# Prefix-pooled attention with a stencil ahead of it: natural layout, triangular products on TensorE, half of the vertical stencils on GpSimd

## The diff under test

Nearly every function is rewritten; what stays is the mathematics.

- **Tiles.** A tile is now 126 output rows and its two neighbour rows, so that a tile has its own borders. There are 32 such tiles and a 33rd with the last 32 rows of both batches. Tiles of the two batches alternate pairwise (17 pairs); a group holds two tiles of each batch. x1 stays in SBUF as rows (`X1`).
- **Stencil.** Rows stay on partitions: `stencil` on PE is one 128x512 product of `tri` with the tile. POOL adds left and right neighbours of every pair (`left_right`). `evict` on DVE adds the square and that sum. For the seven pairs in `ASIDE` PE does nothing: two more loads bring the tile shifted up and down by a row (`near`), POOL adds them (`above_below`), ACT writes a factor of x into PSUM (`factor_of_x`), and DVE does three operations instead of two.
- **Scores.** `turn` transposes x1 (four per tile), taking every fourth feature, because W1 is loaded in whole rows; `w1_product` stays; `scores` is one column per tile.
- **Prefix.** No scans. ACT scales an upper-triangular mask by exp(score) (`weights`), and `pooled` on PE multiplies that matrix with the tile's x1. Row 0 of a tile carries the running sum: row 0 of the product is copied into row 0 of the batch's next tile by ACT or DVE (`carry`). Denominators are small products (`lengths`) with sums that POOL keeps up (`sums`); `factors` inverts them.
- **Output.** One DVE operation scales and adds (`output`); stores are of 126 rows.
- **Start.** Four wide products of ones (`warm`) stand in PE's stream among small products that spread zX, zY, zR, v, b1 and the tokens over partitions; these inputs now come as single rows on ACT's queue. The choice of path (`decision`) is worked out ahead of the first `evict`; DVE and ACT branch once, near the end.

The core of the diff:

```diff
+R = P - 2
+ORDER = (0, 2, 1, 3)
+ASIDE = (3, 5, 7, 9, 11, 13, 15)
...
+        def home(p):
+            return U if p in (1, 3) else xps
...
+                if p in ASIDE:
+                    m = aside(p)
+                    if m > 2:
+                        sp.wait_ge(s_ud, m - 2)
+                    for h, i in enumerate(tiles_of(p)):
+                        n, r = place(i)
+                        for q in range(2):
+                            at = r - 2 + 2 * q
+                            sp.dma_start(near[:, m % 2, q, h, :], x[n, at:at + P, :]).then_inc(s_near[m % 2], 16)
...
-            sp.dma_start(W1s[:, :, :], W1.rearrange("(c p) a -> p c a", p=P)).then_inc(s_w, 16)
...
+            sp.dma_start(W1s[:, :, :], W1.rearrange("(p c) a -> p c a", c=DC)).then_inc(s_w, 16)
...
+            def factor_of_x(p):
+                n = kind(p)
+                for h in range(2):
+                    x_there(act, p, h)
+                act.wait_ge(s_ev, gone(p))
+                act.wait_ge(s_tri, 2)
+                nc.scalar.activation(home(p)[:, :, :], xin[:, p % XS, :, :], ACT.Identity,
+                                     bias=cdia[:, n:n + 1], scale=nzR[:, n:n + 1]).then_inc(s_u, 1)
...
+                for m in range(GB):
+                    i = in_order(GB * k + m)
+                    nc.scalar.activation(M4[:, k % 2, i - GB * k, :], maskT[:, 0, :], ACT.Copy, scale=e[:, i:i + 1]).then_inc(s_M, 1)
...
+                pool.tensor_tensor(to[:, :, 0:D:D - 1], src[:, :, 1:D - 1:D - 3], src[:, :, 1:D - 1:D - 3], ALU.add)
+                pool.tensor_tensor(to[:, :, 1:D - 1], src[:, :, 0:D - 2], src[:, :, 2:D], ALU.add).then_inc(s_lr, 1)
+
+            def above_below(p):
+                m = aside(p)
+                pool.wait_ge(s_near[m % 2], near_loaded(p))
+                pool.wait_ge(s_ev, p - 2)
+                pool.tensor_tensor(sq[:, p % 3, :, :], near[:, m % 2, 0, :, :], near[:, m % 2, 1, :, :], ALU.add).then_inc(s_ud, 1)
...
+            def evict(p):
+                w, n, to = len(tiles_of(p)), kind(p), home(p)[:, 0:len(tiles_of(p)), :]
+                if p in ASIDE:
+                    m = aside(p)
+                    dve.wait_ge(s_u, m)
+                    vec.tensor_tensor(to, to, xin[:, p % XS, :, :], ALU.mult).then_inc(s_ux, 1)
+                    dve.wait_ge(s_ux, m)
+                    dve.wait_ge(s_ud, m)
+                    vec.scalar_tensor_tensor(out=to, in0=sq[:, p % 3, :, :], scalar=z[:, 1, n:n + 1], in1=to,
+                                             op0=ALU.mult, op1=ALU.add).then_inc(s_vert, 1)
+                    dve.wait_ge(s_vert, m)
+                else:
+                    m = inside(p)
+                    dve.wait_ge(s_A, m)
+                    dve.wait_ge(s_sq, m)
+                    vec.scalar_tensor_tensor(out=to, in0=sq[:, p % 3, 0:w, :], scalar=nzR[:, n:n + 1], in1=to,
+                                             op0=ALU.mult, op1=ALU.add).then_inc(s_sqd, 1)
+                    dve.wait_ge(s_sqd, m)
+                dve.wait_ge(s_lr, p + 1)
+                vec.scalar_tensor_tensor(out=X1[:, 2 * p:2 * p + w, :], in0=lr[:, p % 3, 0:w, :], scalar=z[:, 0, n:n + 1], in1=to,
+                                         op0=ALU.mult, op1=ALU.add).then_inc(s_ev, 1)
...
+                vec.scalar_tensor_tensor(out=outs[:, j % OS, :], in0=bank(j), scalar=fac[:, i:i + 1], in1=X1[:, i, :],
+                                         op0=ALU.mult, op1=ALU.add).then_inc(s_o, 1)
...
+                    last = mm(home(p)[:, h, :], tri[:, n, :], xin[:, p % XS, h, :], start=True, stop=True)
...
-                    mm(to, xin[:, p % XS, i % 2, c * P:(c + 1) * P], tri[:, n, :], start=True, stop=False)
-                    last = mm(to, loc[:, p % LS, i % 2, c * P:(c + 1) * P], ident[:, :], is_transpose=True, start=False, stop=True)
...
+                    last = nc.tensor.transpose(tps[:, i % 2, c * P:(c + 1) * P], X1[:, i, c:D:DC], ident[:, :])
...
+                weights = Mz[:, :] if j == LAST else M4[:, k % 2, i - GB * k, :]
+                mm(bank(j), weights, X1[:, i, :], start=True, stop=True).then_inc(s_U, 1)
...
+            for k in range(KG):
+                j = GB * (k - 1)
...
                 if k >= 1:
-                    w1_product(k - 1)
-                if k >= LAG:
-                    back_x1(j + 1)
-                if k >= 2:
-                    turn_L(k - 2)
-                stencil(GB * k + 2)
+                    w1_product(k)
+                if k == KG - 1:
+                    w1_last()
+                if k + 1 < KG:
+                    for i in group(k + 1)[0:2]:
+                        turn(i)
```

More of the change, by code:

```diff
@@ L143, in build @@
+        s_x = [[sem(f"s_x_slot{k}_{h}") for h in range(2)] for k in range(XS)]
         s_small = sem("s_small")
@@ new lines, in _ @@
+            columns()
+            squared(0)
+            squared(1)
+            squared(2)
+            for i in (0, 1):
+                keep_x1T(i)
+            factor_of_x(3)
+            for i in (2, 3):
+                keep_x1T(i)
+            squared(4)
+            for k in range(KG):
+                j = GB * (k - 1)
+                if k == KG - 1:
+                    keep_x1T(LAST)
+                tanh(k)
+                if k + 1 < KG:
+                    for i in group(k + 1)[0:2]:
+                        keep_x1T(i)
+                else:
+                    tanh_last()
+                if k >= 1:
+                    carry(j)
+                    carry(j + 1)
+                if 2 * k + 6 < PAIRS:
+                    squared(2 * k + 6)
+                exp(k)
+                if k + 1 < KG:
+                    for i in group(k + 1)[2:4]:
+                        keep_x1T(i)
+                else:
+                    exp_last()
+                if 2 * k + 5 in ASIDE:
+                    factor_of_x(2 * k + 5)
+                weights(k)
@@ L428, in _ @@
+            for p in range(5):
+                local(p)
+            for k in range(KG):
+                if 2 * k + 5 < PAIRS:
+                    local(2 * k + 5)
+                sums(k)
+                if 2 * k + 6 < PAIRS:
+                    local(2 * k + 6)
         @block.vector
@@ new lines, in carry, with middle, ending @@
+            def carry(j):
+                at, to = carried(j)
+                dve.wait_ge(s_U, j + 1)
+                dve.wait_ge(s_T, to + 1)
+                vec.tensor_copy(X1[at:at + 1, to, :], bank(j)[0:1, :]).then_inc(s_cv, 1)
+            def middle(j):
+                for m in (0, 1):
+                    if not by_act(j + m):
+                        carry(j + m)
+                    output(j + m)
+            def ending():
+                middle(GB * (KG - 2))
+                middle(GB * (KG - 2) + 2)
+                factors(KG - 1)
+                factors_last()
+                for j in range(GB * (KG - 1), TILES):
+                    output(j)
@@ new lines, in _ @@
+            settings()
+            constants()
+            tridiagonal(0)
+            tridiagonal(1)
+            biases()
+            decision()
+            for p in range(4):
+                evict(p)
+            for k in range(KG - 1):
+                j = GB * (k - 1)
+                if k >= 1:
+                    middle(j)
+                evict(2 * k + 4)
+                if k >= 1:
+                    middle(j + 2)
+                else:
+                    tridiagonal(2)
+                    first_carries()
+                if 2 * k + 5 < PAIRS - 1:
+                    evict(2 * k + 5)
+                factors(k)
@@ L763, in _ @@
+            dve.wait_ge(s_fast, 1)
+            short = dve.value_load(fasti[0:1, 0:1])
+            with dve.If(short == 0):
+                ending()
+                types()
+                for n in range(NB):
+                    general(n)
+            with dve.Else():
+                ending()
         @block.tensor
@@ new lines, in _ @@
+            mm(col[:, 0:1], rows[:, 0, :], one[0:1, 0:1], start=True, stop=True)
+            mm(col[:, 1:2], rows[:, 1, :], one[0:1, 0:1], start=True, stop=True).then_inc(s_col, 1)
+            warm(192)
+            pe.wait_ge(s_z, 1)
+            pe.wait_ge(s_vabs, 1)
+            pe.wait_ge(s_tf, 1)
+            mm(total, one[:, 0:1].to_broadcast([A, P]), vabs[:, :], start=True, stop=True)
+            mm(tall, unit, tfrow[:, :], start=True, stop=True).then_inc(s_v1, 1)
+            stencil(0)
@@ L897 @@
+            lengths_last()
+            for j in range(GB * (KG - 1), TILES):
+                pooled(j)
 _INS = ["x", "condB_zX", "condB_zY", "condB_zR", "itok_B_0_2", "L1_cond_W1", "L1_cond_b1", "L1_cond_v"]
```

1147 lines of the change are left out of this document (568 added, 579 removed).

## The program it belongs to

```python
# x: (2, 2048, 512); zX, zY, zR: (2,); W1: (512, 128); b1, v: (128,)
yp_x = jnp.pad(y, ((0, 0), (0, 0), (1, 1)), mode='reflect')
lap_x = (yp_x[:, :, :-2] - 2.0 * y + yp_x[:, :, 2:]) / (dx * dx)
yp_y = jnp.pad(y, ((0, 0), (1, 1), (0, 0)), mode='reflect')
lap_y = (yp_y[:, :-2, :] - 2.0 * y + yp_y[:, 2:, :]) / (dy * dy)
du_dt = zX[:, :, None] * lap_x + zY[:, :, None] * lap_y + zR[:, :, None] * y * (1.0 - y)
...
attn_in = jnp.tanh(jnp.einsum('bsd,da->bsa', hidden, W1) + b1)
scores = jnp.einsum('bsa,a->bs', attn_in, v)
...
p = jax.nn.softmax(masked_scores, axis=-1)
cnt = jnp.sum(mask, axis=-1).astype(hidden.dtype)
pooled = jnp.einsum('bjl,bld->bjd', p, hidden) / cnt[..., None]
```

## The kernel as it stood

| | |
|---|---|
| time, median of 3 runs | 156.53 us (156.5 to 156.8) |
| profiled execution: span from first to last instruction | 154.9 us |
| busy, share of the span | PE 81%, DVE 80%, ACT 56%, POOL 22% |
| DMA moved | 17.35 MB, mean 112 GB/s |
| mean granted TensorE clock | 0.956 of 2.4 GHz |
| one group in the middle (93.04 to 108.27 us) | 15.23 us |

### Its profile

The page is one execution under the profiler, slowest core; times in us unless marked ns, Lnnn a source line. Parts: engine busy times, 40 slices in busy tenths (PEclk is TensorE's granted clock), DMA queues, the critical chain, the costliest instruction groups (busy, mean ns, idle before and its releaser), DMA issues.

```text
span 154.9 us, 2363 instructions
## 1 busy us (share of the span) xinstructions
PE 125.3 (81%) x792; PEld 99.9 (64%) x792; DVE 123.2 (80%) x176; ACT 86.8 (56%) x122; POOL 34.7 (22%) x50
## 2 busy tenths in 40 slices
PE   2948799969919997993599969996999999386680
PEld 2938695853819477483596659665957947284570
DVE  0087786969999989996659989999995599399991
ACT  3092969549615946955049574957513824616370
POOL 3051202404920850370004800580000000000000
PEclk9995999999996999999569999999999999999999
DMA  1791434044030404300365007400520240045396
GB/s 35 259 313 31 131 102 185 0 138 135 0 135 4 138 0 135 140 0 2 117 225 203 0 0 253 158 0 0 198 77 0 107 163 2 2 147 198 147 340 258
DMA packets 10438, 17.35 MB, mean 112 GB/s; under 512 B 1654, under 2 KB 2166, under 8 KB 10424
## 3 DMA queue, kind: packets, MB, share of 16 engines
q1 hardware_dynamic: 10136, 17.18, 32.0%
q10 hardware_dynamic: 288, 0.00, 0.1%
HBM read 8.79 MB, written 8.39 MB: 111 GB/s over the span
## 4 chain that ended last, share of the span: by engine, by line
DVE 47%; PE 18%; issue 16%; DMA 8%; ACT 4%; DVEq 2%; SPq 1%; POOL 0%; ACTq 0%
DVE G L572 21%; DVE lr L257 9%; DMA xin<-in_x 8%; PE xbk L820 5%; PE xps L779 4%; DVE L_r L561 4%; DVE outs L713 4%; PE qbk L835 4%; DVE loc L472 3%; PE hps L790 2%; ACT outs L345 2%; PE xps L780 2%; DVE rden L509 1%; ACT xs L275 1%; DVE fac L586 1%
## 5 line engine op out<-in xcount | busy, mean ns | idle before, releaser
L779 PE MATMUL xps<-tri,xin 128*128 128x128 f32 x256 | 48.3, 293 | 9.2 <-DVE loc L472 7.0
L779 PEld LDWEIGHTS xps<-tri,xin 128*128 128x128 f32 x256 | 41.9, 204 | 12.3 <-issue 12.2
L780 PE MATMUL xps<-ident,loc 128*128 128x128 f32 x128 | 36.3, 284 | 0.0
L292 ACT ACTIVATE x1T<-xps 128x512 f32<-128x512 f32 x32 | 19.0, 592 | 21.2 <-PE xps L780 21.2
L790 PE MATMUL hps<-x1T,W1s 128*128 128x512 f32 x64 | 29.0, 596 | 0.1
L572 DVE TENSOR_TENSOR_SCAN G<-ab,G,x1T 128x512 f32<-128x512 f32 x24 | 29.0, 1262 | 0.0
L345 ACT ACTIVATE outs<-qbk,fac 128x512 f32<-128x512 f32 x27 | 17.8, 686 | 13.2 <-PE qbk L835 9.4
L820 PE MATMUL xbk<-ident,x1T 128*128 128x128 f32 x96 | 15.6, 290 | 11.6 <-DVE outs L713 11.6
L403 POOL COPY xs<-xs 128x2 f32<-128x2 f32 x16 | 8.7, 547 | 67.9 <-ACT xs L275 67.8
L257 DVE TENSOR_TENSOR lr<-xs 128x1024 f32<-128x1024 f32 x10 | 19.0, 1900 | 5.7 <-POOL xs L404 4.2
L275 ACT ACTIVATE xs<-xin,z 128x1024 f32<-128x1024 f32 x16 | 18.3, 1143 | 7.5 <-DMA z<-in_condB_zY 4.7
(11 more groups left out here) (64 smaller groups left out, 101.3 us busy)
## 6 DMA issues: line engine op xcount, KB each, us to landing
xin<-in_x SPq DMA_DIRECT2D x16, 512.0 KB, 3.5
out<-outs SPq DMA_DIRECT2D x32, 256.0 KB, 2.2
W1s<-in_L_cond_W SPq DMA_DIRECT2D x1, 256.0 KB, 7.3
dec<-in_x SPq DMA_DIRECT2D x2, 62.0 KB
dec<-in_x SPq DMA_DIRECT2D x4, 2.0 KB
z<-in_condB_zX ACTq DMA_DIRECT2D x1, 1.0 KB, 4.4
z<-in_condB_zR ACTq DMA_DIRECT2D x1, 1.0 KB, 5.1
z<-in_condB_zY SPq DMA_DIRECT2D x1, 1.0 KB, 6.7
```

Source lines behind the costliest of these rows:

```text
L292: nc.scalar.activation(x1T[:, k % RS, :, b * P:(b + 1) * P], xps[i % XP][:, :].rearrange("p (c t) -> p c t", c=DC), ACT.Copy).then_inc(s_x ...
L779: mm(to, xin[:, p % XS, i % 2, c * P:(c + 1) * P], tri[:, n, :], start=True, stop=False)
L780: last = mm(to, loc[:, p % LS, i % 2, c * P:(c + 1) * P], ident[:, :], is_transpose=True, start=False, stop=True)
```

## Expected

PE was taken to bound at 12.1 us per group: first `pooled` at 30.6, six groups less 0.4 to 102.8, plus 11.6 and 3.7 for a span of 118.1, plus 1.6 outside: about 120 us, range 113 to 136.

## Timing with the edit

The kernel now needs 25.2% less time.

The changed kernel takes 117.26 us, median of four executions (116.94 to 119.32), against 156.67 beside it: the ratio is 0.748, 95% interval 0.742 to 0.753. A second series gave 117.95 and 0.749 (0.743 to 0.755). The forecast was 120.0, range 113 to 136. Executions of the changed kernel differ by up to 3 us (116.94 to 120.0), so differences of a microsecond are read from the traces.

A forecast was written before the change was run, and what follows sets the result against it.

The forecast's parts named there:

- The bound: Middle groups: PE and DVE nearly equally busy before; afterwards PE sets the pace, W1 starts about 12 us apart.
- two thirds: Share of the 36 us gain put down to 8 groups at 12.1 in place of 15.2 us.
- PE's sum: PE's work per middle group: 11.65 us of products and transposes plus an estimated 0.5, taken as 12.1 us.
- restarts: PE starting again behind waits only just met: an estimated 0.5 us added per group.
- DVE's loop: Inside stencil to next through DVE: 10.8 us, below PE's 12.1; as rival 13 to 14.5 per group, 126 to 135 us, chance 0.12.
- met about a microsecond early: PE's wait of `stencil` for `evict`: satisfied about a microsecond before PE gets there, 10.8 us against 12.1.
- POOL's third addition: One of three POOL additions per group, each priced at 1.89 us, 5.7 together, hidden.
- The start: Opening: z values at 5.0 us, first stencil at 7.6, first `pooled` at 30.6 us.
- The half clock: Granted clock of 0.50 expected again in the opening, so stencil 0 takes 3.4 us instead of 1.7.
- The end: Behind the 25th `pooled`: 11.6 us to the last output, then 3.7 to the end of the span.
- Strided transposes: `turn` weight loads with a four-element step take twice as long: 1.76 us more per group, 133 us, chance 0.27.
- Exclusion: POOL's additions and DVE's operations block each other: about 17 us per group, 159 us, slower than before, chance 0.06.

## Afterwards

### Why the prediction was right, point by point

**The bound.** Right: W1 starts lie 11.82 us apart, four transposes in 0.48, PE is busy throughout the middle, `evict` at 1.28 beside POOL's additions. Halving W1 and emptying ASIDE show from both sides that it is PE that bounds. Of the 39.7 us less span, eight groups shorter by 3.41 make 27.3, the "two thirds" of the prediction; the other 12 lie in the start and the end. What the tiles of 126 rows, the alternating batches or the triangular products are worth each by itself, no run here shows.

**PE's sum.** The 12.1 was 11.65 of work and 0.5 for restarts. The work was nearly right: in the timeline above W1 3.52 (3.43 predicted), transposes 1.98 (1.76), `pooled` 3.44, stencil 1.71, scores 0.81 (0.88), denominators 0.36 (0.44), together 11.82. The restarts were mis-sized: in the middle there are none, because every wait was met before PE came to it. Of the transposes' excess of 0.22, the run with neighbouring features gives back 0.21 (0.95 to 0.87 at one place, 1.03 to 0.90 at the other).

**DVE.** 10.5 predicted, 10.63 measured: carries 0.67 where 0.69 was taken, with some luck, as the rows have 0.69 only for ACT; an output between a carry and the next operation takes 0.65 in place of 0.60. PSUM in and out at once costs nothing, as assumed.

**DVE's loop.** Predicted 10.8, 11.17 when it runs free. From the stencil's start to the `evict` it is 2.00 us, not 1.88, the inside evict takes 2.69 in place of 2.5, and 0.10 pass between the end of the ASIDE evict and the next stencil. The sentence that the wait "is met about a microsecond early" should have said 0.7.

**ACT, POOL, loads.** Hidden, as predicted: 7.6 and 6.7 us a group. POOL's third addition was mis-sized, 2.41 in place of 1.89. The load queue's share came out at 64.8% of the span, with 24.52 MB, against 24.2 MB and some 60%; 17.18 and 7.3 add up to 24.5, so the 24.2 was a slip.

**The start.** The two stencils of the start in PE's timeline, and the window in which the clock was at half:

```profile
6.71 3.08 PE L871 MATMUL xps<-xin,tri 128*128 128x512 f32 x4 [0.43 <-DVE tri L612]
9.58 2.53 PE L871 MATMUL U<-xin,tri 128*128 128x512 f32 x4
```

```profile
7.46:10.88 3.42, 3.42 (x5) 1.35 (x4) 1.72 (x6) 2.11 (x2) 3.42 (x5) 0.50 1.04 389
```

First `pooled` at 29.52, predicted 30.6. Of the 1.1, 0.9 come from the first stencil, which began at 6.71 and not at 7.6: the z values were there at 4.24 in place of the estimated 5.0. (The terms that the prediction names behind the 5.0 add up to 7.1, not 7.6.) The half clock was expected and came, from 7.46 to 10.88, so that stencil 0 took 2.87, between 1.72 and the 3.43 predicted. In other executions it took 1.82 or 3.58: a single number for this term was too sharp. With this opening the first `pooled` came anywhere from 28.78 to 31.11, so that the profiled one lies as near as it does is partly luck.

**The end.** 15.18 us from the 25th `pooled`, predicted 15.3, by two errors that cancel. DVE's last output in the timeline:

```profile
111.52 0.75 DVE L697 SCALAR_TENSOR_TENSOR outs<-tps,fac,X 128x512 f32<-128x512 f32 x1 [0.40 <-PE tps L946]
```

It ends 12.25 us behind the 25th `pooled`, where 11.6 was predicted, and 2.93 before the span does, where 3.7 was predicted. The 2.9 us by which the span fell short of 118.1 are 1.1 from the start, 1.7 from the six groups (70.5 in place of 72.2), and 0.1 here. Outside the span lie 1.7 in the profiled execution, about the 1.6 taken.

**The rivals.** Strided transposes: the mechanism is there and was priced eight times too high, 0.21 us for sixteen in place of 1.76. The Trainium skill's rule (SBUF — State Buffer, "Door 1: The DMA port swizzle") that each crossing to a new 16-byte line pays agrees with the load's 213 ns against 146; the doubled time was the prediction's own assumption, and the load does not take it. One of the two signs that the prediction named for this rival, weight loads near 0.2 us, did appear; the other, 0.88 for four transposes, did not, so the first alone was no sign. Exclusion: real for two operands in SBUF, and absent with one (product 1.60 against 1.21 us). DVE's loop: real too, 0.66 us behind.

### What to carry to other kernels

Price an engine's group by start-to-start distances, and the loop that leads back to it as well: here they were 11.83 and 11.17, so the next step (more pairs aside) bought 1.4 us on the one and lost 2.2 on the other. An operation of DVE that must run beside POOL should have no more than one operand in SBUF; PSUM was free. Where one engine is busy without a gap, leave it so: in the profiled execution each wait of 2.2 us was followed by a fall of the granted clock that cost 3.4 more, though another execution shows no such fall. The transposes of neighbouring features are the one edit that gained, 1.2 us in the trace.
